# Two attention outputs in one PSUM bank, and weight transposes in the freed bank between the last heads

## The diff under test

The outputs of the two query blocks of the second attention now share bank 6, in halves of 256 columns; only the very first matmul of a batch carries the start flag. Bank 7 takes the transposes of weight blocks 0 to 3 (gate and up), one block each behind the probabilities of units 44, 47, 50 and 53, and ScalarE copies each behind its probability copies of the same unit. Blocks 4 and 5 (down) are transposed behind the gate and up products of tile 0, into banks 5 and 7, and the wait for all six copies moves into down. An activation of one element with the Silu function is put on ScalarE after the last unit.

```diff
--- before.py
+++ after.py
@@ -144,6 +144,8 @@
         ksq = view(r2 + 7168, [2, 512])
         kn1 = view(r2 + 8192, [2, 512])
 
+        weights_at = {44: 0, 47: 1, 50: 2, 53: 3}
+
         xqT = view(on_at, [NB, NC, 2 * P])
 
         w0 = r2 + 3584
@@ -671,6 +673,16 @@
                                             start=(k == 0), stop=(k == SE // P - 1))
                 last.then_inc(l_pv, 1)
 
+            def weight_columns(i, bk):
+                pe.wait_ge(mx_done, NM // 3 * (i // 2 + 1))
+                if 1 <= i < 4:
+                    pe.wait_ge(f_wTs, i)
+                for k in range(8):
+
+                    f = (i // 2) * 2048 + (k * D + (i % 2) * P if i < 4 else (i % 2) * INT + k * P)
+                    last = nc.tensor.transpose(bank(bk, bf16)[:, k * P:(k + 1) * P], mx_q[:, f // MC, f % MC:f % MC + P], idb)
+                last.then_inc(f_wT, 1)
+
             def project1(n):
                 b, h = n // H1, n % H1
                 pe.wait_ge(l_o, n + 1)
@@ -678,8 +690,8 @@
 
                     pe.wait_ge(y_used, 2 * b)
                 for a in range(2):
-                    nc.tensor.matmul(bank(6 + a)[:, 0:D], oT1[:, n % 2, a * P:(a + 1) * P], Wo1[:, h, :],
-                                     start=(h == 0), stop=(h == H1 - 1)).then_inc(l_wo, 1)
+                    nc.tensor.matmul(bank(6)[:, a * D:(a + 1) * D], oT1[:, n % 2, a * P:(a + 1) * P], Wo1[:, h, :],
+                                     start=(h == 0 and a == 0), stop=(h == H1 - 1), skip_group_check=True).then_inc(l_wo, 1)
 
             queries(0)
             query_squares(0)
@@ -700,6 +712,8 @@
                 scores1(2 * n + 4)
                 query_squares(n + 3)
                 p_columns(2 * n + 3)
+                if n in weights_at:
+                    weight_columns(weights_at[n], 7)
                 project1(n)
 
 
@@ -709,15 +723,6 @@
             pe.wait_ge(q_T, NH)
             pe.wait_ge(q_ms, NH)
             pe.wait_ge(y_used, 2 * NB)
-
-            pe.wait_ge(mx_done, NM)
-            for i in range(6):
-                for k in range(8):
-
-                    f = (i // 2) * 2048 + (k * D + (i % 2) * P if i < 4 else (i % 2) * INT + k * P)
-                    last = nc.tensor.transpose(bank(1 + i, bf16)[:, k * P:(k + 1) * P], mx_q[:, f // MC, f % MC:f % MC + P], idb)
-                last.then_inc(f_wT, 1)
-            pe.wait_ge(f_wTs, 6)
 
             def gate_up(t):
 
@@ -739,6 +744,7 @@
 
             def down(t):
                 pe.wait_ge(f_iq, t + 1)
+                pe.wait_ge(f_wTs, 6)
                 if t:
                     pe.wait_ge(f_iTs, t)
                 for k in range(IB):
@@ -752,6 +758,8 @@
                 last.then_inc(f_y, 1)
 
             gate_up(0)
+            weight_columns(4, 5)
+            weight_columns(5, 7)
             gate_up(1)
             for t in range(NT):
                 if t + 2 < NT:
@@ -945,6 +953,12 @@
                 nc.scalar.activation(oT1[:, n % 2, :], bank(5)[:, 0:2 * P], ACT.Identity,
                                      bias=bv1[:, g:g + 1]).then_inc(l_o, 1)
 
+            def weight_copy(i, bk):
+                act.wait_ge(f_wT, i + 1)
+                src = bank(bk, bf16)
+                dst = (WgT[:, 0, :], WgT[:, 1, :], WuT[:, 0, :], WuT[:, 1, :], WdT[:, :, 0:P], WdT[:, :, P:2 * P])[i]
+                nc.scalar.activation(dst, src if i < 4 else src.rearrange("p (k n) -> p k n", k=8), ACT.Copy).then_inc(f_wTs, 1)
+
             query_copies(0)
             query_copies(1)
             exps1(0)
@@ -960,12 +974,10 @@
                 p_copy(2 * n + 2)
                 exps1(2 * n + 4)
                 p_copy(2 * n + 3)
-
-
-            for i, dst in enumerate([WgT[:, 0, :], WgT[:, 1, :], WuT[:, 0, :], WuT[:, 1, :]] + [WdT[:, :, c * P:(c + 1) * P] for c in range(2)]):
-                act.wait_ge(f_wT, i + 1)
-                src = bank(1 + i, bf16)
-                nc.scalar.activation(dst, src if i < 4 else src.rearrange("p (k n) -> p k n", k=8), ACT.Copy).then_inc(f_wTs, 1)
+                if n in weights_at:
+                    weight_copy(weights_at[n], 7)
+
+            nc.scalar.activation(st[:, 508:509], st[:, 507:508], ACT.Silu)
 
             def qa_copy(t):
                 act.wait_ge(f_qT, t + 1)
@@ -987,6 +999,8 @@
 
             qa_copy(0)
             gate(0)
+            weight_copy(4, 5)
+            weight_copy(5, 7)
             qa_copy(1)
             gate(1)
             for t in range(NT):
@@ -1407,7 +1421,7 @@
                     softmax_max(u + 3)
                 for a in range(2):
                     dve.wait_ge(l_wo, NJ * (b + 1))
-                    V.scalar_tensor_tensor(out=x[:, 2 * b + a, :], in0=bank(6 + a)[:, 0:D], scalar=st[:, 6:7], in1=x[:, 2 * b + a, :],
+                    V.scalar_tensor_tensor(out=x[:, 2 * b + a, :], in0=bank(6)[:, a * D:(a + 1) * D], scalar=st[:, 6:7], in1=x[:, 2 * b + a, :],
                                            op0=ALU.mult, op1=ALU.add).then_inc(y_used, 1)
                 dve.wait_ge(y_used, 2 * b + 2)
                 dve.wait_ge(mx_done, (NM // NB) * (b + 1))
```

## The computation

```python
x = x + tanh(g_xattn[1]) * _L1_xattn_ref(_layernorm(x), ctx, mask, ...)   # 16 heads of 128, 4 kv heads, 512 keys
x = x + tanh(g_ffn[1]) * _L1_ffn_ref(_layernorm(x), w_gate, w_up, w_down)

# _L1_xattn_ref
q, k = rmsnorm(q), rmsnorm(k)
probs = softmax(q @ k.T / sqrt(128) + mask)
out = (probs @ v).reshape(b, s, 16 * 128) @ Wo

# _L1_ffn_ref: hidden size 1024; both operands quantized to a block format of 32 along the contraction
_mx_linear = lambda x, w: einsum('bsh,oh->bso', q_act(x), q_w(w))
inter = silu(_mx_linear(x, w_gate)) * _mx_linear(x, w_up)
return _mx_linear(inter, w_down)
```

## Where the time went without the edit

| | |
|---|---|
| median of 3 runs | 1112.52 us (1110.85 to 1113.27) |
| the profiled execution | 1112.51 us, span 1110.6 us, mean granted TensorE clock 0.88 |
| TensorE matmul busy | 928.4 us (84%) |
| VectorE busy | 885.2 us (80%) |
| ScalarE busy | 645.1 us (58%) |
| GpSimd busy | 172.5 us (16%) |
| chain that ended last | PE 49%, DVE 30%, issue 9%, ACT 6%, POOL 3% |

### Profiler output for the unedited kernel

One profiled execution on the slowest core, in us unless ns is written; L12 is line 12 of the kernel. 1 busy time (PEld: TensorE's weight loads), 2 busy tenths in 40 slices (PEclk: granted clock), 3 DMA queues, 4 the chain that ended last, 5 costly groups with the idle time before them and its releaser, 6 DMA issues.

```text
span 1110.6 us, 16562 instructions
## 1 busy us (share of the span) xinstructions
PE 928.4 (84%) x5794; PEld 598.3 (54%) x5794; DVE 885.2 (80%) x1751; ACT 645.1 (58%) x1063; POOL 172.5 (16%) x289
## 2 busy tenths in 40 slices
PE   2766777778787876879997899999999999999755
PEld 1543222234454543445555677777777777777433
DVE  5968799999999999994552578788878887888496
ACT  0558666777766866773442555555555555555533
POOL 5440011100100111011231011111111111111022
PEclk8869555578887988888998999999999999999887
DMA  4400599999999999998003000000000000000000
GB/s 152 166 1 0 98 171 171 169 182 182 180 167 169 172 181 163 183 180 221 0 1 114 1 1 1 1 1 1 1 1 1 1 1 1 1 1 1 1 10 29
DMA packets 277682, 85.37 MB, mean 77 GB/s; under 512 B 266848, under 2 KB 274272, under 8 KB 277344
## 3 DMA queue, kind: packets, MB, share of 16 engines
q1 hardware_dynamic: 273712, 78.40, 37.7%
q10 hardware_dynamic: 3888, 5.91, 1.6%
HBM read 16.14 MB, written 1.05 MB: 15 GB/s over the span
## 4 chain that ended last, share of the span: by engine, by line
PE 49%; DVE 30%; issue 9%; ACT 6%; POOL 3%; DMA 1%; ACTq 0%; DVEq 0%; POOLq 0%
DVE arena L1115 24%; PE PS L670 11%; PE PS L649 9%; PE PS L659 5%; PE PS L626 5%; PE PS L681 5%; ACT arena L784 3%; PE PS L591 2%; PE PS L597 2%; PE PS L637 2%; POOL arena L365 1%; PE PS L520 1%; PE PS L479 1%; PE PS L411 1%; DMA arena<-in_x 1%
## 5 line engine op out<-in xcount | busy, mean ns | idle before, releaser
L1115 DVE TENSOR_SCALAR_CACHE_REDUCE arena<-PS,arena 128x1024 f32<-128x1024 f32 x256 | 330.0, 1311 | 26.8 <-PE PS L479 10.4
L851 ACT ACTIVATE arena<-arena 128x2048 int16<-128x2048 f32 x128 | 256.5, 2004 | 107.4 <-POOL arena L306 107.2
L479 PE MATMUL PS<-arena 128*128 128x512 bf16 x512 | 202.5, 487 | 86.4 <-DVE arena L1115 83.9
L926 ACT ACTIVATE arena<-arena 128x512 f32<-128x512 f32 x128 | 92.6, 724 | 171.4 <-DVE arena L1269 171.4
L649 PE MATMUL PS<-arena 128*128 128x512 f32 x256 | 133.3, 603 | 0.0
L670 PE MATMUL PS<-arena 128*128 128x256 f32 x512 | 127.1, 391 | 1.3 <-ACT arena L936 1.3
L479 PEld LDWEIGHTS PS<-arena 128*128 128x128 bf16 x512 | 33.3, 103 | 169.1 <-DVE arena L1115 164.6
L670 PEld LDWEIGHTS PS<-arena 128*128 128x128 f32 x512 | 92.3, 189 | 31.4 <-ACT arena L936 21.1
L343 POOL TENSOR_TENSOR arena<-arena 128x2 f32<-128x2 f32 x64 | 44.6, 697 | 379.0 <-DVE arena L1253 379.0
L492 PEld LDWEIGHTS PS<-arena 128*128 128x128 f16 x2048 | 76.3, 101 | 49.5 <-issue 29.5
L1266 DVE SCALAR_TENSOR_TENSOR arena<-PS,arena 128x512 f32<-128x512 f32 x128 | 95.7, 748 | 2.8 <-PE PS L649 1.9
(11 more groups left out here) (171 smaller groups left out, 1332.0 us busy)
## 6 DMA issues: line engine op xcount, KB each, us to landing
arena<-in_ctxT SPq DMA_DIRECT2D x4, 512.0 KB, 10.8
arena<-arena SPq DMA_TRANSPOSE x128, 4.5
arena<-in_Wq SPq DMA_DIRECT2D x1, 2048.0 KB, 7.4
arena<-in_Wo SPq DMA_DIRECT2D x1, 2048.0 KB, 12.9
arena<-in_x ACTq DMA_DIRECT2D x1, 1024.0 KB, 9.6
arena<-in_Wg SPq DMA_DIRECT2D x1, 1024.0 KB, 5.3
arena<-in_Wu SPq DMA_DIRECT2D x1, 1024.0 KB, 7.9
arena<-in_Wd SPq DMA_DIRECT2D x1, 1024.0 KB, 11.2
```

The costliest lines, as they stand in the source:

```text
L479: last = nc.tensor.matmul(bank(2 * half + n), QT[:, u, :], kT[:, (u % H0) // 2, half * 1024 + n * 512:half * 1024 + (n + 1) * 512], start= ...
L851: nc.scalar.activation(e16[:, u % 4, :], nS[:, u % 2, :], ACT.Exp, bias=nb1[:, u % 2:u % 2 + 1], scale=-1.0, accum_out=sA[:, u:u + 1]).the ...
L926: nc.scalar.activation(sE[:, j % 2, :], sS[:, j % 2, :], ACT.Exp, bias=st[:, 260 + j % 4:261 + j % 4], accum_out=st[:, 264 + j % 4:265 + j ...
L1115: V.tensor_scalar(nS[:, u % 2, half * 1024:(half + 1) * 1024], PS[:, 2 * half:2 * half + 2, :].rearrange("p a b -> p (a b)"), nsq[:, u:u + ...
```

## Measured

The kernel needs nearly the same time, 0.47% less.

The changed kernel takes 1107.17 us (median, 1105.76 to 1107.96) against 1112.66 us for the kernel before, timed beside it: a ratio of 0.9953, 95% interval 0.9941 to 0.9966, so 5.5 us less.

A forecast was written before the change was run, and what follows sets the result against it. TensorE nearly fills the second attention (428.95 of 440 us); behind its serial end VectorE sets the pace (41.24 of 51 us). Sum: 1112.5 - 7.2 + 1.9 + 0.2 = 1107.4 us, range 1105.2 to 1109.8.

The forecast's parts named there:

- The path it named: Behind the attention's last projection: the first product waits only for the outputs, so VectorE starts about 7.2 us earlier.
- the shared bank itself would add no wait: Second attention: sharing the bank costs nothing, as the first projection of a batch already waits for both adds.
- The first mis-sized term: VectorE 7.2 us earlier: Start of the feed-forward: VectorE's first product moves from 1053.6 to 1046.4, and the end moves with it.
- The second mis-sized term: 2.1 us among the heads: Second attention: four groups of eight transposes cost 1.9 us on nearly full TensorE, the copies on ScalarE 0.2.
- The way to no gain that it named: Heads: each copy delays the next exponentials, 5.6 us in all; VectorE gains only 5; 1113 us; same 0.09, slower 0.05.
- The table load: End of the second attention: the Silu table load moves ahead, under the last projection; no size of its own.

## Review

### Why the prediction was right

It forecast 1107.4 us and a gain of 5.1; measured were 1107.17 and 5.5. The path it named is the one that the traces show, but two of its terms were mis-sized: the gain came out 0.5 us smaller and the price 0.8 us smaller than forecast. That the sum comes within 0.4 us of the measured gain is in part luck, as the two errors make up for each other.

**The main cause.** The transposes and copies of six weight blocks stood alone between the last projection of the attention and the first product of the feed-forward. Taking four of them into the heads and two behind the first product brings VectorE's first product from 13.73 to 7.05 us behind the last output copy (ScalarE's copy of the last unit's attention output), 6.68 us earlier. From that product to the end it takes 56.96 us before and 56.95 after, so all of it reaches the end. The price is 1.27 us among the heads, and 0.18 us is a difference between the two executions ahead of unit 45, which the change does not explain: -6.68 + 1.27 - 0.18 = -5.59, the difference of the spans.

**Which part of the change did it.** By the distance from the last output copy to the first query transpose of the feed-forward: 9.13 us before; 7.30 us with only the wait for the two down blocks relaxed; 5.47 us with only the four gate and up blocks moved into the heads; 2.83 us with both. The move is worth 3.66 us (about four copies of 0.94) alone and 4.47 behind the relaxed order, the relaxed order 1.83 us alone and 2.64 behind the move. From the move its price of 1.27 us goes off: it is then worth 2.4 and 3.2 us. By time, the order alone gave a ratio of 0.9994 (0.9978 to 1.0011) and the move alone 0.9970 (0.9958 to 0.9983); together 0.9953. So the freed bank carries the larger half, by about 0.6 us: without it there would be no place for the transposes while the attention runs, as the attention uses all eight banks. That the shared bank itself would add no wait held: with only the bank shared and nothing among the heads the 18 units behind unit 45 took 116.70 us, against 116.75 before.

**The first mis-sized term: VectorE 7.2 us earlier.** It was 6.68. The term put VectorE's first product at the end of VectorE's own input steps. In the changed kernel's trace VectorE waited another 0.63 us, since seven of the eight products took 3.11 us, at a granted clock of 0.67 from 1045 to 1050 us, between the two levels of 1.2 and 2.4 GHz. In two traces of the same order of work behind the last output copy (one with most transposes among the heads left out, one without the early table load) eight of them took 1.90 us and seven 1.67 us at a granted clock of 1.00 from 1040 to 1045 us (2.4 GHz), VectorE did not wait, and the stretch was 6.44 us, 7.29 less than before. In a third (the copies among the heads shortened) the eight took 3.57 us, VectorE waited 0.87 us, and the stretch was 7.28 us. The prediction had allowed for a first product between 1045.5 and 1047 us and took the sum as if VectorE never waited for it; the slow products are the late end of what it allowed.

**The second mis-sized term: 2.1 us among the heads.** It was 1.27. The step that failed is that TensorE, busy 97% of the stage, pays each added transpose in full (4 x 0.47 us), and that the four copies cost 0.2 us together (at its own bound of 0.1 each it would have been up to 0.4). A group did add 0.51 us to TensorE, but 0.2 us of it fell into a wait that was there before: the weight load of the product with the values stood 0.32 us for ScalarE's probability copy, in ten of the eleven units from 925 to 1000 us. Each group cost 0.30 to 0.39 us. The copies cost nothing: with them cut from 1024 columns to 16 the 18 units behind unit 45 took 118.01 us (118.02 with whole copies, 116.75 before the change), and with seven of eight transposes left out but whole copies they took 116.74.

**The way to no gain that it named** was that each copy delays the next exponentials by its length. ScalarE did run without a pause behind the copy, but VectorE's maximum, which the exponentials need, came no earlier; the copy of 1.01 us just fits into the time in which ScalarE waited for it. The exponentials ahead of unit 51's output copy, before and after:

```profile
962.40 0.73 ACT L926 ACTIVATE arena<-arena 128x512 f32<-128x512 f32 x1 [0.71 <-DVE arena L1269]
```

```profile
962.89 0.72 ACT L934 ACTIVATE arena<-arena 128x512 f32<-128x512 f32 x1
```

They come 0.49 us later, which is what this unit was late already.

**The table load.** The prediction listed it without giving it a price, and it has none: without it the kernel took a ratio of 0.9939 (0.9919 to 0.9958), no slower than with it. Before the change the Silu still waited 0.68 us for TensorE after the load:

```profile
1051.83 1.02 ACT L980 ACTIVATE arena<-PS 128x1024 f32<-128x1024 f32 x1 [0.68 <-PE PS L736]
```

In the changed kernel with the load back in its old place, and with the products at the high clock, the Silu ended at 1044.42 and VectorE was busy with its input steps until 1045.0. The Trainium skill, in "ScalarE: Activation LUTs" (section "What ACT_TABLE_LOAD costs"), states about 1.28 us for the load and about 1.38 more for a drain. The trace agrees on the first (1.28 us) and shows no sign of the second where the load stood between two activations: the copy ended at 1042.09, the load ran from 1042.11, and the Silu started at 1043.40. The measurement decides.

**What stays open.** Why the first products ran at the low clock in some traces and at the high one in others, with the same idle time ahead of them (1.17 us in front of the query transposes), was not settled. The kernel before has one trace, with the products at the low clock (3.59 us), so how much its own stretch of 13.73 us varies is not known.

### What to carry to other kernels

Work that prepares the next stage and depends on nothing in this one belongs among the units of the stage that has room, and the bank for it can come from outputs that are small enough to share one; then order what is left so that only the inputs of the first product stand ahead of it. To price such a move, look at which engine the stage has least room on, and there subtract the waits that the added work can fill: the time that the work adds on an engine that is 97% busy (0.51 us a group here) is an upper limit of the price (0.30 to 0.39 us), not the price. Once the next stage is held by another engine (VectorE here), only the start of that engine's first step counts, and making ready earlier what is ready before it anyway, a table load for example, is worth nothing.

### What the hardware showed that was not expected

- The same eight products ran at different clocks from one trace to another, with the same order of work between the last output copy and them: 3.57 us with the copies among the heads shortened, at a granted clock of 0.73 from 1045 to 1050 us, and 1.90 us with most transposes left out, at 1.00 from 1040 to 1045 us (2.4 GHz). In the kernel before they took 3.59 us, at 0.50 of full speed from 1050 to 1055 us (1.2 GHz). VectorE's first product came 7.28 and 6.44 us behind the last output copy in the first two, 0.84 us apart.
- A group of eight 128x128 transposes in bf16 delays the float32 matmuls behind it by 0.51 us, 64 ns each, though a single matmul record of this kind is 0.22 us long: the records overlap, and the spacing is the cost.
- A copy of 128x1024 (1.01 us) on ScalarE, which is busy 238 of 440 us in this stage, four times among 18 units, left their time the same within 0.01 us as copies of 16 columns (0.17 us).
